# Who makes the low and high parts of the second layer's weights: VectorE and ScalarE in the attention steps, in place of ScalarE and GpSimd

## What was changed

Chunks 4 to 7 are the second layer's MLP weights, 128x1024 each; 8 to 10 are the value weights and the query and key weights of the heads stage, 128x512 each, and the value chunk now comes first of those three. Before, ScalarE made the high parts of chunks 4 and 5 at the end of step 7, of 6 and 7 in step 9, of two more at the end of step 12 and of the last at the end of step 13, and GpSimd made the low part of each. Now ScalarE makes the high parts in steps 8 to 11, behind its copies of the next step's turned rows, and VectorE makes the low parts in the same steps, behind the second half of the attention's residual. GpSimd keeps the splits of chunks from 11 on. In steps 0 to 3 nothing changes. The wait of a chunk's high part for the split of the chunk before it is dropped for chunks 5 to 10.

```diff
+    out += [("heads_v", None, 0, KD * D, "values", 0, None)]
     out += qkv("heads_qk", None, 2 * D, (3 * B - 1, "v1"))
-    out += [("heads_v", None, 0, KD * D, "values", 0, None)]
...
-SPLIT_AFTER = {8: [4, 5], 9: [6, 7], 12: [8, 9, 10], 20: [15, 16]}
-HIGH_AT = {7: [4, 5], 9: [6, 7], 12: [8, 9], 13: [10]}
+SPLIT_AFTER = {20: [15, 16]}
+LOW_AT = {0: [0], 1: [1], 2: [2], 3: [3], 8: [4, 5], 9: [6], 10: [7, 8], 11: [9, 10]}
...
         def chunk_free(eng, c):
             eng.wait_ge(raw_in[c % 2], 16 * (c // 2 + 1))
-            if c:
+            if c == 4 or c >= LATE:
                 eng.wait_ge(w_split, c)
...
                 for c in SPLIT_AFTER.get(u, []):          # GpSimd
-                    if c < LATE:
-                        low_weights(pool, c)
-                    else:
-                        split_weights(pool, c)
+                    split_weights(pool, c)
...
                     copy_item(u, 2)                       # ScalarE, attention
-                    for c in HIGH_AT.get(u, []):
+                    for key in prep_keys(u + 1)[:2]:
+                        take(u + 1, key)
+                    for c in LOW_AT[u] if u >= B else []:
                         high_weights(c)
-                    prep(u + 1)
+                    for key in prep_keys(u + 1)[2:]:
+                        take(u + 1, key)
...
-                    for c in HIGH_AT.get(u, []):          # ScalarE, MLP
-                        high_weights(c)
...
                 residual(u, "xn", [1])                    # VectorE, attention
-                if u < B:
-                    split_weights(dve, u)
+                for c in LOW_AT[u]:
+                    if u < B:
+                        split_weights(dve, c)
+                    else:
+                        low_weights(dve, c)
```

## The computation

```python
h = emb[x] + pos[None]                          # 4 batches of 512 tokens, 256 wide
for l in range(2):                              # two layers
    q, k, v = h @ wq[l], h @ wk[l], h @ wv[l]
    wei = where(causal, q @ k.T / sqrt(256), -inf)
    h = layer_norm(h + softmax(wei) @ v @ wo[l], ga[l], ba[l])
    m = relu(h @ wup[l] + bup[l]) @ wdown[l] + bdown[l]       # 256 -> 1024 -> 256
    h = layer_norm(h + m, gm[l], bm[l])
h = h + multi_head_attention(norm(h))           # 16 heads
h = h + top1_of_8_experts(norm(h))
h = h + linear_attention(norm(h))               # 16 heads
h = h + top2_of_16_experts(norm(h))             # with a capacity for each expert
```

## Baseline

| | |
|---|---|
| median of 3 runs | 1191.54 us (1190.25 to 1205.9) |
| time of the profiled execution | 1197.17 us |
| its span in the profile | 1195.4 us |
| mean granted TensorE clock | 0.881 |
| busy PE / DVE / ACT / POOL | 989.5 / 743.7 / 431.7 / 249.7 us (83 / 62 / 36 / 21 %) |
| chain that ended last, by engine | PE 68%, DVE 15%, issue 6%, ACT 4%, DMA 3%, SPq 2%, POOL 2% |

### Its profile

The page is one execution under the profiler, slowest core; times in us unless marked ns, Lnnn a source line. Parts: engine busy times, 40 slices in busy tenths (PEclk is TensorE's granted clock), DMA queues, the critical chain, the costliest instruction groups (busy, mean ns, idle before and its releaser), DMA issues.

```text
span 1195.4 us, 16345 instructions
## 1 busy us (share of the span) xinstructions
PE 989.5 (83%) x5748; PEld 781.0 (65%) x5748; DVE 743.7 (62%) x2051; ACT 431.7 (36%) x821; POOL 249.7 (21%) x222
## 2 busy tenths in 40 slices
PE   6888998778888887878898899999887863599992
PEld 5777887656676764444454456777675753599992
DVE  2567776466877766675666634565645664488870
ACT  2323223244323124554544532111144331366661
POOL 6000001010010001122212112000000136478874
PEclk8999999899999997787876779789988975799996
DMA  9150001000000423252232010000000031477754
GB/s 240 34 212 32 1 1 36 1 19 1 10 2 1 124 65 88 59 152 50 77 100 59 18 36 1 1 1 1 1 18 1 32 120 45 138 182 202 190 109 103
DMA packets 54585, 76.50 MB, mean 64 GB/s; under 512 B 8522, under 2 KB 34508, under 8 KB 54224
## 3 DMA queue, kind: packets, MB, share of 16 engines
q1 hardware_dynamic: 46320, 65.92, 18.1%
q0 software_dynamic: 8192, 9.65, 5.1%
HBM read 51.53 MB, written 27.74 MB: 66 GB/s over the span
## 4 chain that ended last, share of the span: by engine, by line
PE 68%; DVE 15%; issue 6%; ACT 4%; DMA 3%; SPq 2%; POOL 2%; POOLq 0%; DVEq 0%; ACTq 0%
PE ring L942 35%; PE s_bank L942 16%; PE pt_bank L942 6%; PE o_bank L942 5%; PE ring L969 2%; DVE s_bank L2016 2%; DVE stats L1786 2%; DVE xT_hl L1889 2%; PE pt_bank L1410 1%; DVE xn L1806 1%; DVE xn L1813 1%; ACT xT_hl L1472 1%; DMA group<-least_hl 1%; POOL slots_x L904 1%; POOL summed L923 1%
## 5 line engine op out<-in xcount | busy, mean ns | idle before, releaser
L942 PE MATMUL ring<-wide_hl,hid_hl 128*128 128x256 f32 x1344 | 172.4, 287 | 8.8 <-DVE xT_hl L1889 4.9
L2016 DVE CUSTOM_DVE_ANT_0 s_bank<-s_bank,causal 128x512 f32<-128x512 f32 (+3 forms) x256 | 120.8, 511 | 87.8 <-PE s_bank L942 87.8
L942 PEld LDWEIGHTS ring<-wide_hl,hid_hl 128*128 128x128 f32 x1344 | 165.9, 193 | 14.0 <-DVE xT_hl L1889 6.7
L942 PE MATMUL s_bank<-group 48*128 48x128 f32 (+7 forms) x384 | 98.6, 444 | 30.8 <-DVE least L2016 13.4
L880 POOL TENSOR_SCALAR_AFFINE_SELECT weights<-weights 128x512 f32<-128x512 f32 x64 | 40.2, 640 | 324.4 <-ACT weights L1544 324.4
L942 PEld LDWEIGHTS s_bank<-group 48*128 48x128 f32 (+1 forms) x384 | 53.2, 222 | 76.6 <-DVE least L2016 45.3
L942 PE MATMUL ring<-xT_hl,wide_hl 128*128 128x512 f32 x384 | 94.7, 402 | 5.1 <-DVE xT_hl L1889 3.2
L942 PEld LDWEIGHTS ring<-xT_hl,wide_hl 128*128 128x128 f32 x384 | 72.2, 191 | 23.4 <-DVE xT_hl L1889 3.7
L1544 ACT ACTIVATE weights<-s_bank 128x512 f32<-128x512 f32 (+1 forms) x96 | 50.2, 523 | 95.2 <-PE s_bank L942 93.4
L923 POOL DMA_INDIRECT summed<-probT,target x48 | 77.2, 1607 | 32.7 <-DVE share L2416 12.5
L1889 DVE TENSOR_TENSOR xT_hl<-ring,xT_hl 128x512 fp32r<-128x512 f32 x62 | 41.4, 688 | 50.9 <-ACT xT_hl L1472 50.4
(11 more groups left out here) (248 smaller groups left out, 1926.7 us busy)
## 6 DMA issues: line engine op xcount, KB each, us to landing
qk<-in_w_rows SPq DMA_DIRECT2D x32, 512.0 KB, 4.8
stacks<-stacked SPq DMA_DIRECT2D x32, 256.0 KB
group<-stacks SPq DMA_DIRECT2D x64, 128.0 KB, 2.9
slots_x<-kvm SPq DMA_DIRECT2D x20, 256.0 KB, 4.3
probT<-slots_x SPq DMA_DIRECT2D x16, 260.0 KB
group<-stacks SPq DMA_DIRECT2D x64, 64.0 KB, 2.9
fold_raw<-in_fold_w SPq DMA_DIRECT2D x2, 1024.0 KB, 6.7
vodd<-in_L_tok_wup SPq DMA_DIRECT2D x4, 512.0 KB, 7.9
```

Of the source, the lines that this page charges most:

```text
L942: return pe.matmul(out, lhsT, rhs, start=start, stop=stop, **kw)
L2016: ins = dve.tensor_tensor_reduce(out=cells, in0=cells, in1=causal[:, T - w:T], scale=1.0, scalar=3.0e38, op0=ALU.add, op1=ALU.min, accum_o ...
```

## On the chip

New time over old: 0.9862, so faster.

The changed kernel took 1182.36 us (median of 20 runs), the kernel before 1196.87 us in runs on the same chips; the ratio is 0.9862, with a 95% interval of 0.9838 to 0.9887. By the ratio 16.5 us are gained (13.5 to 19.4). The ratio leaves out the four longest runs of the changed kernel (1189.61 to 1193.24 us), which count as slow because they lie over 1.5% above its fastest run, 1171.17 us; by the medians of all 20 runs each, 14.5 us are gained. The prediction, from a time before of 1191.54 us, had said 7.

A forecast was written before the change was run, and what follows sets the result against it. It took TensorE as the bound inside the steps and VectorE between them, from 195 to 350 us. Gains of about 8 us less 1 us of cost gave minus 7 us: 1184.5 us, range 1178 to 1191 us.

The forecast's parts named there:

- The handover: Handover to the second layer: 2.1 and 1.9 us gained, as two groups of multiplications no longer stand still beside GpSimd's subtractions.
- Step 9: In step 9: 2.1 us gained by removing GpSimd's subtractions beside VectorE.
- The ends of steps 12 and 13: At 320 and 347 us: about 1 us gained each, where a pair of MLP subtractions takes 2.37 us instead of 1.29.
- The cost: Seven subtractions added on VectorE: 1 us charged in all; step 8 delays q's low part about 0.8 us, mostly covered.
- The time is given back by a lower clock behind: Stages behind: TensorE, its gaps closed, is granted a lower clock and the gain is lost with some more, 1196 us.

## Looking back

### Why the direction was right and the size too small

The kernel became faster because GpSimd's subtractions no longer run beside VectorE's normalising multiplications and the last subtractions of the MLP. A subtraction of GpSimd reads SBUF, and while it runs a VectorE instruction with two operands in SBUF stands still: four multiplications of 1.67 us took 3.81 and 3.55 us in the handover to the second layer, TensorE idled 4.15 us for them, and with two of the seven chunks put back the idle time was 4.28 us again and the kernel took 0.9961 of the time before, where the whole change takes 0.9862. The Trainium skill, "SBUF — State Buffer", section "Who interferes with whom", says the same: a VectorE instruction with two SBUF inputs contends with a GpSimd instruction that reads SBUF, one with at most one SBUF input (outside the modes that use both ports) doesn't. The traces agree with both halves: 3.81 us against 1.67, and 0.48 and 0.69 us unchanged beside GpSimd where one operand is in PSUM.

Point by point:

- The handover. The prediction read 2.1 and 1.9 us from the two stretched groups and took them as the whole gain there. TensorE's 4.15 us of idle time did vanish. What was missing is that TensorE, idle that long, then ran at 0.50 of its clock: the turning took 1.94 us for 1.41 and the next 48 matmuls 7.67 for 5.93. That is 2.3 us more, and filling the idle time with useless matmuls in the kernel before brought them back to 1.17 and 5.92 us with VectorE as slow as ever. The prediction named the clock only as a way to lose.
- Step 9. 2.1 us were forecast. The idle time of 3.26 us ahead of TensorE's product is gone, but in that stretch the 22 matmuls were busy for 6.05 us at a granted clock of 0.72 after, 4.63 us at 1.00 before: 1.8 us are left of it. In two kernels that kept the rest of the change but made no low part on VectorE in step 8 (GpSimd made those of chunks 4 and 5, or of all seven) the clock stayed at 1.00 there and the gain was 2.1 us; in all three traces in which VectorE made two wide ones there and TensorE waited some 0.5 us for q, the clock was 0.72. So these 0.3 us seem to belong to the cost; why the clock falls is not shown.
- The ends of steps 12 and 13. 1 us each was forecast, from the stretched MLP subtraction. Step 13 had that (a wait of 1.07 us for the subtraction). Step 12 had it twice: the second subtraction there also stretched the normalising multiplications behind (2.70 us for 1.67), and TensorE waited 1.06 and 1.07 us. The term was 2 us and is 3.2; with the three narrow chunks alone put back, steps 12 and 13 became 3.1 us longer.
- The cost. 1 us was charged; q's low part was to come late in step 8, with v's matmuls covering most of it. They did not cover it: it is v's matmuls that wait, 0.53 us. Steps 10 and 11 cost nothing: from the turning of step 10's rows to the first matmul of step 12 both traces take 45.5 us. So it is 0.5 us, or 0.8 with the 0.3 of step 9.
- "The time is given back by a lower clock behind" did not happen: from step 14 to the end the two traces take 831.5 and 832.3 us, and the mean granted clock is 0.881 and 0.886.

Summed, 4.15 + 2.3 + 1.8 + 3.2 - 0.5 gives about 11 us, against 7. The stretch of the trace that holds all of it, from step 7's last product to step 14's first matmul, shortened from 169.9 to 157.6 us, 12.3 us; 1.5 of them are a fall of the clock behind step 13 in the kernel before (48 matmuls in 7.45 us for 5.92). That fall does not go with GpSimd: with the three narrow chunks put back these matmuls took 5.92 us, and with chunks 4 and 5 put back, where no subtraction runs there, 7.01. So the trace locates 11 to 12.3 us, the medians of all runs say 14.5, and the timed ratio 16.5, at least 13.5. The remaining 2 us or more are not located. The profiled executions differ by another 3.1 us ahead of the stretch, but there the changed kernel with ScalarE's copies at their old places, whose code in those steps is that of the changed kernel, took almost as long as the kernel before (193.5 us against 194.0), so it need not be the change's; and behind the stretch single executions scatter from 830.5 to 838.0 us, which hides a difference of that size. Whether later stages gain on the average stays open.

What was mis-sized, then, is the sum "2.1 and 1.9 us at the handover ... about 8 us": at the handover the stall was priced at VectorE's own delay, and the 2.3 us that an idle TensorE paid afterwards were left out, as was the second stall of step 12, 1.07 us. That the forecast of 1184.5 us lies so near the measured 1182.36 is luck: its 7 us were taken off 1191.54 us, the median of three runs, and 20 runs have 1196.87, from which the same sum gives 1189.9. Taking the work away from GpSimd was not needed for the gain either: with GpSimd making the same low parts at the new places, beside instructions that read PSUM, the ratio was 0.9889 (0.9825 to 0.9952) and the stretch 156.8 us. And ScalarE's copies of the four wide chunks at their old places cost nothing (0.9859; 156.9 us). The dropped wait and the new order of the chunks were not tested by themselves; the terms above leave nothing in that stretch for them.

### What to carry to other kernels

Before work is given to GpSimd because it is free, look up in the timeline which VectorE instructions will run beside it: here those with two SBUF operands stopped beside GpSimd's subtractions (3.81 us for 1.67), and those with one operand in PSUM went on (0.48 and 0.69 us, as alone). Where such a stop is on TensorE's path, look also at the granted clock and the length of the matmuls behind the gap; the same matmuls at two lengths tell what the gap costs a second time. A move of place can be worth as much as a move to another engine.

### What was not expected of the hardware

With the splits done earlier, GpSimd's two clearings of v buffers also start earlier, and one of them meets VectorE's copies of the hidden rows. The timeline of the kernel after:

```profile
300.05 2.65 DVE L2100 CAST hid_hl<-probT 128x512 fp32r<-128x512 f32 x2
300.27 1.81 POOL L864 MEMSET vodd<- 128x2048 f32 x1
...
303.21 0.41 DVE L2100 CAST hid_hl<-probT 128x512 fp32r<-128x512 f32 x1
```

Two casts took 2.65 us where one alone takes 0.41 to 0.43 (in three of the other kernels, with the clearings there too, 2.60 to 3.94 us): a GpSimd instruction that only writes held up a VectorE cast with a single SBUF operand. In the kernel before the same clearings (1.81 us each, from 349.12 us) ran beside multiplications with two SBUF operands, and those kept their 1.66 us. So it depends on both instructions, not on GpSimd being busy. TensorE had enough work queued, and the stall cost nothing.
